# Six of the last sixteen output tiles added by identity matmuls on TensorE, with the copy out of PSUM on ScalarE

### What does this kernel compute?

```python
x = x + conv_block(_ln_c(x), ...)        # 7x7 depthwise conv, layernorm, two matmuls with gelu
t = _to_tokens(x)
t = t + _L0_ffn_ref(_ln_t(t), W, V, gamma, beta)
x = _from_tokens(t, x)

def _L0_ffn_ref(x, W, V, gamma, beta):
    Wx = normalised(einsum('bti,hi->bth', x, W))   # over batch and time
    def step(yt, wx_t):
        yt = sigmoid(wx_t + yt @ Vt)
        return (yt, yt)
    _, ys = scan(step, y0, Wx over time)
    return ys
```

### Which lines change?

Tiles 17, 20, 22, 25, 28 and 30 are no longer added by VectorE. For each of them TensorE waits for the tile's load and does four float32 matmuls with the identity as weights: each half of 512 columns first takes in the tile, then, accumulating in PSUM, the states. The two PSUM tensors `bank_h` take turns. ScalarE copies the 1024 columns of PSUM over the tile in SBUF. VectorE adds the other ten tiles. The stores keep their order, 16 to 31, and wait for the engine that has the tile. The TensorE transpose for the flag now stands behind the six tiles in TensorE's order.

```diff
--- before.py
+++ after.py
@@ -79,6 +79,7 @@
 LATE_TILES = 8
 LOAD_LAG = 2
 OUT_T2 = OUT_COLS // P
+TENSOR_TILES = (1, 4, 6)
 TILE_BLOCKS = OUT_COLS // BLOCK
 
 
@@ -236,6 +237,7 @@
         late_in = [sem(f"late_in{k}") for k in range(LATE_TILES)]
         late_out, differ0 = sem("late_out"), sem("differ0")
         tile_sum = [sem(f"tile_sum{m}") for m in range(NP)]
+        tensor_sum, tensor_kept = sem("tensor_sum"), sem("tensor_kept")
         re_tile_in, re_tile_sum, re_tile_out = sem("re_tile_in"), sem("re_tile_sum"), sem("re_tile_out")
         re_in, re_turned, re_sum, re_sq, re_sum2, re_mean2, re_spread, re_var = (
             sem(f"re_{n}") for n in ("in", "turned", "sum", "sq", "sum2", "mean2", "spread", "var"))
@@ -312,6 +314,21 @@
 
             at = tile.rearrange("p (t e f) -> p t e f", e=2, f=F)
             return eng.tensor_tensor(at, at, states[:, m, bass.ds(j * OUT_T2, OUT_T2), :, :], ALU.add)
+
+        def by_tensor(j):
+
+            return j >= PAIR_TILES and j % 8 in TENSOR_TILES
+
+        def tile_of(j):
+            return out_tile[:, j % OUT_RING, :] if j < RING_TILES else late_tile[:, j - RING_TILES, :]
+
+        def wait_tile(eng, j):
+            if j < RING_TILES:
+                eng.wait_ge(tile_in[j % OUT_RING], j // OUT_RING * 16 + 16)
+            else:
+                eng.wait_ge(late_in[j - RING_TILES], 16)
+
+        tensor_tiles = [j for j in range(OUT_TILES) if by_tensor(j)]
 
         block = ctx.enter_context(nc.Block())
 
@@ -388,9 +405,15 @@
             for j in range(OUT_RING):
                 load_tile(j)
 
+            def wait_sum(j):
+                m = j // PAIR_TILES
+                if by_tensor(j):
+                    sp.wait_ge(tensor_kept, tensor_tiles.index(j) + 1)
+                else:
+                    sp.wait_ge(tile_sum[m], len([i for i in range(m * PAIR_TILES, j + 1) if not by_tensor(i)]))
+
             def store_tile(j):
-                m = j // PAIR_TILES
-                sp.wait_ge(tile_sum[m], j - m * PAIR_TILES + 1)
+                wait_sum(j)
                 sp.dma_start(out[j], out_tile[:, j % OUT_RING, :]).then_inc(tile_out[j % OUT_RING], 16)
 
 
@@ -410,7 +433,7 @@
             for j in range(PAIR_TILES, RING_TILES):
                 store_tile(j)
             for k in range(LATE_TILES):
-                sp.wait_ge(tile_sum[1], RING_TILES - PAIR_TILES + k + 1)
+                wait_sum(RING_TILES + k)
                 sp.dma_start(out[RING_TILES + k], late_tile[:, k, :]).then_inc(late_out, 16)
             for k in range(OUT_RING):
                 sp.wait_ge(tile_out[k], 16 * len(range(k, RING_TILES, OUT_RING)))
@@ -662,6 +685,10 @@
                 warm_steps(act, lambda s, step: state(
                     m, s, step, state0[:, m, s, :].rearrange("p (e t) -> p e t", e=2)))
                 main_steps(act, lambda s, step: state(m, s, step + WARM, states_at(m, s, step)))
+
+            for i, j in enumerate(tensor_tiles):
+                act.wait_ge(tensor_sum, i + 1)
+                nc.scalar.activation(tile_of(j), bank_h[i % 2][:], ACT.Copy).then_inc(tensor_kept, 1)
 
             act.wait_ge(flag_ready, 1)
             good = act.value_load(flag[0:1, 0:1], min_val=0, max_val=1)
@@ -993,12 +1020,10 @@
 
             for s in range(STREAMS):
                 dve.wait_ge(state_ready[s], NP * COUNTS[s])
-            for j in range(PAIR_TILES, RING_TILES):
-                dve.wait_ge(tile_in[j % OUT_RING], j // OUT_RING * 16 + 16)
-                add_states(dve, out_tile[:, j % OUT_RING, :], 1, j - PAIR_TILES).then_inc(tile_sum[1], 1)
-            for k in range(LATE_TILES):
-                dve.wait_ge(late_in[k], 16)
-                add_states(dve, late_tile[:, k, :], 1, RING_TILES - PAIR_TILES + k).then_inc(tile_sum[1], 1)
+            for j in range(PAIR_TILES, OUT_TILES):
+                if not by_tensor(j):
+                    wait_tile(dve, j)
+                    add_states(dve, tile_of(j), 1, j - PAIR_TILES).then_inc(tile_sum[1], 1)
 
 
             link(compare(dve, 1))
@@ -1199,6 +1224,19 @@
                 warm_steps(pe, lambda s, step: step_v(s, step + (m * COUNTS[s] + 1), state0[:, m, s, :]))
                 main_steps(pe, lambda s, step: main_v(m, s, step))
 
+            for s in range(STREAMS):
+                pe.wait_ge(state_ready[s], NP * COUNTS[s])
+            for i, j in enumerate(tensor_tiles):
+                wait_tile(pe, j)
+                if i >= 2:
+                    pe.wait_ge(tensor_kept, i - 1)
+                for h in range(TILE_BLOCKS):
+                    to = bank_h[i % 2][:, h * BLOCK:(h + 1) * BLOCK]
+                    t2 = (j - PAIR_TILES) * OUT_T2 + h * BT
+                    pe.matmul(to, ident[:], tile_of(j)[:, h * BLOCK:(h + 1) * BLOCK], start=True, stop=False)
+                    last = pe.matmul(to, ident[:], states[:, 1, t2:t2 + BT, :, :], start=False, stop=True)
+                last.then_inc(tensor_sum, 1)
+
             pe.wait_ge(differ, 1)
             pe.transpose(bank_y[0:1, 0:P], flag_f[:, 0:1], ident[:]).then_inc(differ_t, 1)
```

### What did one profiled run look like?

The page is one execution under the profiler, slowest core; times in us unless marked ns, Lnnn a source line. Parts: engine busy times, 40 slices in busy tenths (PEclk is TensorE's granted clock), DMA queues, the critical chain, the costliest instruction groups (busy, mean ns, idle before and its releaser), DMA issues.

```text
span 910.2 us, 15056 instructions
## 1 busy us (share of the span) xinstructions
PE 773.3 (85%) x3563; PEld 522.5 (57%) x3563; DVE 831.7 (91%) x1181; ACT 541.9 (60%) x875; POOL 257.8 (28%) x172
## 2 busy tenths in 40 slices
PE   6536996779988977999999999999999977999920
PEld 5525885668876864555555555555555535556510
DVE  5998899999999679999999999999999867888899
ACT  4302644634433447777777777777877846888820
POOL 4040006000000001444444434434434440019900
PEclk9869998889998999999999999999999998999975
DMA  9809664345644642232222222232222206007985
GB/s 378 272 18 251 160 162 117 91 107 147 162 130 112 162 124 63 78 92 84 78 92 82 79 92 74 87 92 72 89 92 71 79 35 254 1 0 283 371 345 224
DMA packets 52455, 120.68 MB, mean 133 GB/s; under 512 B 9552, under 2 KB 9680, under 8 KB 51664
## 3 DMA queue, kind: packets, MB, share of 16 engines
q1 hardware_dynamic: 52432, 120.42, 42.1%
HBM read 86.84 MB, written 33.55 MB: 132 GB/s over the span
## 4 chain that ended last, share of the span: by engine, by line
PE 54%; DVE 34%; issue 4%; ACT 3%; DMA 3%; SPq 0%; DVEq 0%; ACTq 0%
PE bank_o L1148 11%; PE bank_h L1123 11%; PE bank_h L1191 9%; PE bank_h L1082 7%; PE bank_w L1141 7%; DVE field L738 5%; DVE part L717 5%; DVE part L751 4%; DVE part L752 4%; PE bank_t L1134 3%; PE bank_y L1113 3%; PE bank_t L1105 3%; DMA arena<-in_taps 2%; DVE arena L314 2%; DVE sum L717 2%
## 5 line engine op out<-in xcount | busy, mean ns | idle before, releaser
L1082 PE MATMUL bank_h<-field,arena 128*128 (+1 forms) x1024 | 238.0, 394 | 50.6 <-ACT arena L557 24.9
L1082 PEld LDWEIGHTS bank_h<-field,arena 128*128 128x128 f32 x1024 | 200.3, 197 | 87.4 <-issue 38.5
L500 POOL TENSOR_TENSOR t_r<-t_var,half 128x8 f32<-128x8 f32 x64 | 104.8, 1638 | 416.2 <-DVE t_var L880 416.2
L554 ACT ACTIVATE field<-bank_h,dwb 128x256 f32 (+1 forms) x128 | 61.3, 479 | 130.6 <-PE bank_h L1082 108.3
L614 ACT ACTIVATE arena<-bank_h,b_all 128x1024 f32<-128x1024 f32 x128 | 135.7, 1111 | 1.6
L1148 PE MATMUL bank_o<-arena,w_s 128*64 128x512 f32 x512 | 124.0, 605 | 0.3 <-ACT arena L614 0.3
L967 DVE SCALAR_TENSOR_TENSOR bank_h<-field,bn,bank_h 128x256 f32<-128x256 f32 (+1 forms) x228 | 94.4, 464 | 16.3 <-PE bank_h L1191 15.6
L1123 PE MATMUL bank_h<-y_t,w_high 128*128 128x512 f32 x256 | 106.3, 415 | 1.4 <-DVE y_t L864 0.9
L1123 PE MATMUL bank_h<-y_t,w_rest 128*128 128x512 f32 x256 | 100.3, 392 | 0.0
L864 DVE TENSOR_TENSOR y_t<-bank_y,y_t 64x512 fp32r<-64x512 f32 x128 | 88.2, 689 | 7.2 <-ACT y_t L595 3.3
L630 ACT ACTIVATE arena<-bank_t 128x512 f32<-128x512 f32 x64 | 38.4, 600 | 90.3 <-DVE t_sum L900 90.2
(11 more groups left out here) (128 smaller groups left out, 1118.9 us busy)
## 6 DMA issues: line engine op xcount, KB each, us to landing
arena<-in_taps SPq DMA_DIRECT2D x256, 137.0 KB, 2.9
arena<-in_x_blocks SPq DMA_DIRECT2D x64, 256.0 KB, 2.8
t_dram<-arena SPq DMA_DIRECT2D x64, 256.0 KB, 2.9
field<-in_xa SPq DMA_DIRECT2D x6, 2080.0 KB, 13.2
arena<-t_dram SPq DMA_DIRECT2D x24, 512.0 KB, 6.3
out<-arena SPq DMA_DIRECT2D x24, 512.0 KB, 4.2
field<-in_xa SPq DMA_DIRECT2D x8, 520.0 KB, 10.2
field<-t_dram SPq DMA_DIRECT2D x8, 512.0 KB, 6.9
```

The source lines that it names most:

```text
L500: pool.tensor_tensor(r, t_var[:, (k - 5) % 4, :], half[:], ALU.pow).then_inc(pool_step, 1)
L1082: last = pe.matmul(conv_out[j], tap_ring[:, j, s * TAP_STEP:s * TAP_STEP + P], shifted(s)[:, 2 * m:2 * m + 2, c, 0:ROWS2], start=(s == 0), ...
```

### How fast was the old version?

| what | before |
|---|---|
| median of three runs | 911.88 us |
| span of the profiled execution | 910.2 us |
| profiled execution's own time | the span, 910.2 us (no other figure of that execution is recorded) |
| PE busy | 773.3 us (85%) |
| DVE busy | 831.7 us (91%) |
| ACT busy | 541.9 us (60%) |
| POOL busy | 257.8 us (28%) |
| DMA | 120.68 MB, mean 133 GB/s |

### What happened to the run time?

New time over old: 1.0038, so close to no change.

The changed kernel takes 916.48 us (median, 913.2 to 919.14) against 912.44 us (907.75 to 914.63) of the kernel before, timed beside it. The ratio is 1.0038, 95% interval 1.0022 to 1.0055: slower by some 4 us, where 9 us less were forecast. The profiled execution has a span of 915.0 us against 910.2.

The account below looks back on a forecast made before the run. VectorE bound the end before; then TensorE's path would: 22.3 us of tiles to 894.6, copy to 895.7, stores to about 901, span end near 901.5 instead of 910.2. Predicted 903 us, range 899 to 911.5.

Parts of the forecast that it names:

- VectorE, six tiles relieved, is done 12 us earlier: Behind the recurrence, six tiles (12.0 us) leave VectorE; its ten end near 892.3 us, the seam check comes near 898.
- TensorE at 0.93 us for each 512-column matmul, 3.7 us a tile: TensorE's new path, from 0.232 us per 256-column record: six tiles take 22.3 us, from 872.3 to 894.6 us.
- The strided read, named as the way to a slower kernel: TensorE pays some 2 ns per strided column per pass: 5.9 us a tile, end about 914 us; chance of slower 0.07.
- TensorE's clock stays at 1.00: TensorE's six tiles run at the granted clock of 1.00 that the end of the recurrence still has.
- Copy and stores behind the last tile: After TensorE's tiles: ScalarE copy 1.1 us to 895.7, store landing 4.2 us, perhaps 1.4 us more: about 901 us.
- The order of the stores, which the sum had only for the last two tiles: Tiles 30 and 31 are stored after ScalarE's last copy at 895.7 us and land about 901 us.
- DMA is near full but not the limit: Late loads and stores, 12.6 MB from 865.7 us on, run at 369 GB/s until 900 us, just not later.

### Why was the prediction wrong?

It said that the end of the kernel would move from VectorE to the new path on TensorE, that six tiles there would take 22.3 us at the rate of the convolution's matmuls, and that the time would fall by 9 us to 903 us. Measured was 916.48 us against 912.44, a ratio of 1.0038 (1.0022 to 1.0055): 5 us above the top of the range that it gave (899 to 911.5), and slower where faster was forecast.

**The main cause of the outcome is that TensorE pays for the stride of the states it reads.** A float32 matmul of 512 columns on the tile, adjacent in memory, took 0.86 us; the same on states that lie 130 elements apart took 1.92 us. A tile is thus 5.56 us and not the 3.7 forecast, and six end 33.7 us after VectorE's first tile, later than VectorE alone had done all sixteen (31.9 us). With nothing changed but that the matmuls read as many adjacent states, the kernel took 902.43 us (ratio to the kernel before 0.9869), 14 us less than with the change; the slow matmuls fell to 0.86 us. Counted from VectorE's first tile to the end of the span, that run took 28.5 us, where the forecast had 29.2 (from 872.3 to 901.5), so the rest of the sum was near. The parts were not all right, though: TensorE's tiles came 1.4 us shorter and what follows the last copy 0.8 us longer.

Point by point:

- *VectorE, six tiles relieved, is done 12 us earlier.* Right: its tiles stayed at 2.01 us, and its long reduction before the flag came at 894.6 us in place of 905.6, with a first tile that began 0.8 us later. It gained nothing, as the last stores waited for TensorE's last tile and its copy. The flag came late too: its transpose stood behind TensorE's tiles, and VectorE waited 10.06 us for it.
- *TensorE at 0.93 us for each 512-column matmul, 3.7 us a tile.* This is the step that failed: four matmuls took 5.56 us. The rate was taken from the convolution's matmuls (238.0 us for 1024 records of 256 columns), which read adjacent elements. For the tile half it was nearly right (0.86 us), for the states half it was low by half. The hint lay in the profile before, and the prediction named it: VectorE took 2.00 us for 1024 columns with this stride and 1.17 us for 1032 without.
- *The strided read, named as the way to a slower kernel.* Its condition held. At 5.9 us a tile it put the end of the span at 914 us; the tile measured 5.56 us and the span ended at 915.0. That is near partly by luck: six tiles were 1.3 us shorter than its 35 us, while the stretch began 0.8 us later and the part behind the last copy was 1.4 us longer than reckoned. A slower kernel got a chance of only 0.07, and a change of under half a per cent, which the measured one is, 0.20, though no matmul of the kernel before read with such a stride, and so none spoke against it.
- *TensorE's clock stays at 1.00.* Right: the granted clock was 1.00 in every window from 872 to 908 us.
- *Copy and stores behind the last tile.* The copy took 1.02 us (forecast 1.1), and the last two stores had landed 5.8 us after it (forecast 4.2 + 1.4 = 5.6). What the sum left out is what follows the landing: 1.4 us to the end of the span, where it allowed 0.2. That makes 7.2 us behind the copy in place of 5.8.
- *The order of the stores, which the sum had only for the last two tiles.* Tile 31, done at 893.1 us, left with tile 30 after 907.8. With four tiles on TensorE, where VectorE ended last, the stores held back behind the last copy came down on the end: 7.6 us passed from VectorE's last tile to the end of the span, against 6.0 before the change, with the DMA share at 1.02. What another order would give was not tried.
- *DMA is near full but not the limit.* Right for the end of the changed kernel, though for another reason than thought: with the stores waiting for TensorE, the DMA share was 0.27 from 888 to 892 us.

Rivals that the runs exclude: accumulation into PSUM (with states and tile swapped in order, the states' matmul, now starting the bank, still took 1.92 us and the tile's, accumulating, 0.86); contention with VectorE or DMA (the pieces were 1.92 us with VectorE busy or idle, with DMA at 0.99 or 0.27); the spread of the states over the tensor (the same 512 states, read with four adjacent ones in a row, took 1.12 us in place of 1.92); the mere use of the two extra engines (with four tiles on TensorE in place of six the kernel took 907.0 us, ratio 0.9925). Why a strided read is slow stays open: beside reads of adjacent elements, only single elements and runs of four with a step of 130 were tried. The run with four tiles also shows the other half of the cause: at 5.56 us against 2.01 a tile, six were more than TensorE could carry in the time that VectorE needs for ten.

### What carries over to other kernels?

Before moving an elementwise sum to TensorE, look at the inner stride of what it will read: a matmul's price per column from rows with adjacent operands did not hold for a strided one (1.92 us against 0.86), and the price of the same data on VectorE had told beforehand that the stride was expensive. Divide tiles by the measured price on each engine (here 5.56 and 2.01 us), and count the copy, the last ordered stores and what follows their landing (here 1.0, 5.8 and 1.4 us) behind the slower one. When a whole kernel's start drifts from run to run, compare the stretch that the change touches from its own first instruction.

### What was not expected of the hardware?

- A float32 matmul of 512 columns, two records, took 0.86 us on adjacent elements, 1.12 us on the same states in runs of four and 1.92 us with each element 130 elements from the one before. At the granted clock of 1.00 that is 0.84, 1.09 and 1.88 ns a column and record.
- VectorE, with this stride, took 2.01 us for 1024 elements, 1.96 ns each: nearly what TensorE took per column in each of its two records.
- The strided matmul cost no more at the lower clock: with the tile and the states swapped in order, the granted clock was 0.50 for 3.4 us, and in it a matmul on adjacent elements took 1.71 us in place of 0.86, but one on the strided states, 1.5 us of it at that clock, 1.90 us in place of 1.92. This is one matmul of each.
- The order of reading alone, with the same elements and the same spread, was worth 0.80 us of a 1.92 us matmul, and 916.48 against 906.62 us for the whole kernel.
